# Last norms of the former unit behind later gelus, scratch stores issued by GpSimd, contraction halves outermost in each product

### Which function is being tuned?

```python
def reference(...):
    # x: (16, 4096, 1024) f32
    # attention part, one state space layer with P = 256 complex states
    n  = layernorm(x)
    Bu = einsum('blh,pht->blpt', n, B_mat)
    xs = associative_scan(2x2 recurrence, driven by F1, F2 from Bu, axis=1)
    ys = xs[..., P:, :]
    Cy = einsum('blpt,hpt->blht', ys, C_mat)
    x  = x + layernorm(Cy[..., 0] - Cy[..., 1] + n * D_vec)
    # feed-forward part, weights binarized: row mean of |w| times sign(w)
    n  = layernorm(x)
    h  = gelu(einsum('bsd,hd->bsh', n, bin(w1)) + b1)      # 1024 -> 4096
    o  = einsum('bsh,dh->bsd', h, bin(w2)) + b2            # 4096 -> 1024
    return x + layernorm(o)
```

### Which lines change?

- ScalarE: `last(u - 1, 2)` and `last(u - 1, 3)` (the fourth norm's apply of the former unit) stand behind gelus 8 and 10, not 4 and 6; in units 1 and 2 the one `last` stands behind gelu 8, not 3. `mixed(v, 2)` and `mixed(v, 3)` stand behind gelus 20 and 22, not 22 and 24. Ahead of unit 1 the three `last(0, ...)` come behind the norms 1 and 2 of later units.
- VectorE: `out(u - 1, 2)` and `out(u - 1, 3)` (the last addition, after which the rows are stored) come behind `mix(v, 1)`; `stats1(w, 2)` and `stats1(w, 3)` come earlier, between the `x1`. GpSimd's order follows.
- The stores of the weight sums are issued by GpSimd itself, behind each sum, and no longer by SyncE.
- In each of the seven products both row tiles do the first half of the contraction and then both the second, where before one tile did both halves and then the other.

```diff
--- before.py
+++ after.py
@@ -282,12 +282,6 @@
                     e.wait_ge(d_tw, 16 * 16)
                 e.dma_start(out=w1r[n % 3][:, :], in_=s_w1[a, :, :] if kind == "w" else s_t[a, b, :, :]).then_inc(
                     d_w1s[n % 3], 16)
-
-            def keep_t(hb):
-
-                e.wait_ge(gp_done, G_["T", hb])
-                e.dma_start(out=s_t[:, hb // 8, :, (hb % 8) * 512:(hb % 8 + 1) * 512].rearrange("t q j -> q t j"),
-                            in_=tst.ap().rearrange("q (t j) -> q t j", t=4)).then_inc(d_tw, 16)
 
             def turn1(w, i):
 
@@ -360,20 +354,15 @@
             turn1(2, 2)
             turn1(2, 3)
             turn3(1, 2)
-            keep_t(0)
-            keep_t(1)
-            keep_t(2)
             turn3(1, 3)
             store(0, 0)
             store(0, 1)
-            keep_t(3)
             for u in range(1, PLAIN):
                 v, w = u + 1, u + 2
                 store(u - 1, 2)
                 load_xs(v, 0)
                 store(u - 1, 3)
                 load_ring(8 * u + 3)
-                keep_t(4)
                 load_xl(w, 0)
                 load_xl(w, 1)
                 load_xs(v, 1)
@@ -381,34 +370,23 @@
...
-                keep_t(5)
...
-                keep_t(15)
...
@@ -487,7 +465,9 @@
                 e.tensor_tensor(t[1], w2q(hb + 16, 1), t[0], ALU.subtract, saturate=False).then_inc(gp_done, 1)
                 e.wait_ge(gp_done, G_.did())
                 e.tensor_tensor(t[3], w2q(hb + 16, 0), t[1], ALU.subtract, saturate=False).then_inc(gp_done, 1)
-                G_.did("T", hb)
+                e.wait_ge(gp_done, G_.did("T", hb))
+                e.dma_start(out=s_t[:, hb // 8, :, (hb % 8) * 512:(hb % 8 + 1) * 512].rearrange("t q j -> q t j"),
+                            in_=tst.ap().rearrange("q (t j) -> q t j", t=4)).then_inc(d_tw, 16)
 
             e.memset(mhalf[:, :], -0.5).then_inc(gp_done, 1)
             G_.did()
@@ -520,11 +500,11 @@
             ln(1, 2, 1)
             ln(2, 1, 1)
             ln(2, 1, 2)
-            wsum(0)
             ln(2, 1, 3)
-            ln(4, 0, 0)
             ln(1, 2, 2)
             ln(1, 2, 3)
+            wsum(0)
+            ln(4, 0, 0)
             wsum(1)
             wsum(2)
             ln(4, 0, 1)
@@ -577,11 +557,14 @@
                     ln(2, v, 1)
                     ln(3, v, 2)
                     ln(3, v, 3)
-                    ln(2, v, 2)
-                    ln(2, v, 3)
                 if w < NU:
                     ln(1, w, 2)
+                if v < NU:
+                    ln(2, v, 2)
+                if w < NU:
                     ln(1, w, 3)
+                if v < NU:
+                    ln(2, v, 3)
                 ln(4, u, 0)
                 ln(4, u, 1)
             ln(4, NU - 1, 2)
@@ -732,11 +715,11 @@
                     e.wait_ge(act_done, A_["gelu", u, 31])
                 if n in (3, 5, 6, 7):
                     e.wait_ge(dve_done, V_["S", u, {5: 1, 6: 2, 7: 3, 3: 4}[n], 3])
-                for p in range(2):
-                    for half in range(2):
-                        if n in (4, 5, 6, 7):
-                            g = ring_at(u, 8 + 2 * q + half)
-                            e.wait_ge(d_w1s[g % 3], 16 * (g // 3 + 1))
+                for half in range(2):
+                    if n in (4, 5, 6, 7):
+                        g = ring_at(u, 8 + 2 * q + half)
+                        e.wait_ge(d_w1s[g % 3], 16 * (g // 3 + 1))
+                    for p in range(2):
                         if half == 0:
                             if n == 1 and u > PLAIN:
                                 e.wait_ge(dve_done, V_["c21", u - 1, p])
@@ -1057,35 +1040,31 @@
             if NU > 2:
                 n1(2, 0)
                 n1(2, 1)
-            if NU > 1:
-                n2(1, 0)
-                n2(1, 1)
+            n2(1, 0)
+            n2(1, 1)
+            n1(2, 2)
+            n1(2, 3)
+            n2(1, 2)
+            n2(1, 3)
             last(0, 0)
-            if NU > 2:
-                n1(2, 2)
-                n1(2, 3)
-            if NU > 1:
-                n2(1, 2)
             last(0, 1)
-            if NU > 1:
-                n2(1, 3)
             last(0, 2)
             for u in range(1, NU):
                 v, w = u + 1, u + 2
                 for hb in range(32):
                     gelu(u, hb)
-                    if hb == 3 and u <= PLAIN:
+                    if hb == 8 and u <= PLAIN:
                         last(u - 1, 3)
-                    if hb in (4, 6) and u > PLAIN:
-                        last(u - 1, 2 + (4, 6).index(hb))
+                    if hb in (8, 10) and u > PLAIN:
+                        last(u - 1, 2 + (8, 10).index(hb))
                     if v < NU:
                         if hb == 13:
                             mixed(v, 0)
                         if hb == 15:
                             mixed(v, 1)
+                        if hb == 20:
+                            mixed(v, 2)
                         if hb == 22:
-                            mixed(v, 2)
-                        if hb == 24:
                             mixed(v, 3)
                     if w < NU:
                         if hb == 17:
@@ -1600,9 +1579,9 @@
                 V_.did("a2rep")
             after(V_["a2rep"])
             x1(1, 3)
-            ev(0, 0)
             stats1(2, 2)
             stats1(2, 3)
+            ev(0, 0)
             out(0, 0)
             ev(0, 1)
             for i in range(4):
@@ -1659,12 +1638,13 @@
                 if u > PLAIN:
                     c21(u - 1, 0)
                     c21(u - 1, 1)
-                    out(u - 1, 2)
-                    out(u - 1, 3)
                 sums(u, 0, 1, 2)
                 if v < NU:
                     mix(v, 0)
                     mix(v, 1)
+                if u > PLAIN:
+                    out(u - 1, 2)
+                    out(u - 1, 3)
                 if w < NU:
                     stats1(w, 0)
                     stats1(w, 1)
@@ -1675,12 +1655,15 @@
                 if v < NU:
                     mix(v, 2)
                     mix(v, 3)
+                if w < NU:
+                    stats1(w, 2)
+                if v < NU:
                     x1(v, 2)
+                if w < NU:
+                    stats1(w, 3)
+                if v < NU:
                     x1(v, 3)
                 sums(u, 2, 1, 2)
-                if w < NU:
-                    stats1(w, 2)
-                    stats1(w, 3)
                 sums(u, 3, 1, 2)
                 for g in range(4):
                     sums(u, g, 3)
```

More of the change, by code:

```diff
@@ L383, in sp_program @@
                 load_ring(8 * u + 5)
-                keep_t(5)
                 load_ring(8 * u + 6)
                 load_ring(8 * u + 7)
-                keep_t(6)
                 load_xl(w, 2)
@@ L390, in sp_program @@
                 load_ring(8 * u + 8)
-                keep_t(7)
                 load_ring(8 * u + 9)
-                keep_t(8)
                 load_ring(8 * u + 10)
-                keep_t(9)
                 turn1(w, 0)
@@ L399, in sp_program @@
                 turn3(v, 1)
-                keep_t(10)
                 turn1(w, 2)
@@ L403, in sp_program @@
                 turn3(v, 2)
-                keep_t(11)
                 turn3(v, 3)
-                keep_t(12)
                 store(u, 0)
-                keep_t(13)
                 store(u, 1)
-                keep_t(14)
-                keep_t(15)
             for u in range(PLAIN, NU):
```

### What did one profiled run look like?

The page is one execution under the profiler, slowest core; times in us unless marked ns, Lnnn a source line. Parts: engine busy times, 40 slices in busy tenths (PEclk is TensorE's granted clock), DMA queues, the critical chain, the costliest instruction groups (busy, mean ns, idle before and its releaser), DMA issues.

```text
span 2224.3 us, 31149 instructions; the slowest of 8 cores (2211.9 to 2224.3 us)
## 1 busy us (share of the span) xinstructions
PE 2021.1 (91%) x9287; PEld 940.3 (42%) x9420; DVE 1459.9 (66%) x2313; ACT 866.5 (39%) x1100; POOL 441.9 (20%) x840
## 2 busy tenths in 40 slices
PE   5678988989989899999999999999999999999997
PEld 3445533434434344444444444444444444444443
DVE  7725865475866767675866757586766767585515
ACT  6777514225152433425142342525142342514241
POOL 1110335542030212212030211212021211202101
PEclk9889998999999999999999999999999999999999
DMA  8658525333244444434354454434443444423322
GB/s 253 232 159 252 158 57 166 95 119 111 96 164 105 177 108 161 113 131 144 96 175 103 159 132 162 106 123 145 111 171 95 171 114 155 130 98 121 124 95 85
DMA packets 208868, 304.12 MB, mean 137 GB/s; under 512 B 135064, under 2 KB 143422, under 8 KB 208448
## 3 DMA queue, kind: packets, MB, share of 16 engines
q1 hardware_dynamic: 208704, 302.13, 43.8%
HBM read 228.68 MB, written 41.94 MB: 122 GB/s over the span
## 4 chain that ended last, share of the span: by engine, by line
PE 69%; DVE 14%; issue 9%; ACT 4%; POOL 2%; DMA 1%; SPq 1%; DVEq 0%; POOLq 0%; ACTq 0%
PE pb L701 32%; PE pt L763 13%; PE pc L763 13%; PE pc L672 4%; PE pb L652 3%; PE pt L618 2%; DVE u L1234 2%; ACT gel L993 2%; DVE raw L1184 1%; DVE raw L1186 1%; DVE u L1249 1%; PE pc L717 1%; POOL rsn L469 1%; DVE xs L1317 1%; DVE pool L1386 1%
## 5 line engine op out<-in xcount | busy, mean ns | idle before, releaser
L701 PE MATMUL pb<-n2fm,w1r 128*128 128x512 bf16 x4010 | 931.2, 389 | 113.3 <-ACT gel L993 104.4
L701 PEld LDWEIGHTS pb<-n2fm,w1r 128*128 128x128 fp8e4 x4096 | 406.7, 100 | 618.4 <-issue 167.2
L993 ACT ACTIVATE gel<-pb,b1col,a1col 128x512 f16<-128x512 f32 x512 | 394.3, 776 | 536.3 <-PE pb L701 535.7
L466 POOL TENSOR_SCALAR te<-mv 128x1 f32<-128x1 f32 x256 | 85.0, 332 | 1661.5 <-DVE mv L1190 1646.9
L951 ACT ACTIVATE pool<-pool,rsn 128x1024 f32<-128x1024 f32 x100 | 123.7, 1237 | 396.0 <-POOL rsn L471 385.1
L763 PE MATMUL pt<-w1r,gel 128*128 128x512 fp8e4 x896 | 197.9, 379 | 1.9 <-DVE pool L1372 1.9
L763 PE MATMUL pc<-w2r,gel 128*128 128x512 fp8e4 x896 | 198.0, 379 | 0.0
L469 POOL TENSOR_TENSOR rsn<-te,mhalf 128x1 f32<-128x1 f32 x256 | 178.5, 697 | 38.9 <-POOL te L466 1.5
L763 PEld LDWEIGHTS pt<-w1r,gel 128*128 128x128 f16 x896 | 87.5, 98 | 108.1 <-issue 2.8
L763 PEld LDWEIGHTS pc<-w2r,gel 128*128 128x128 f16 x896 | 87.7, 98 | 105.7
L672 PE MATMUL pc<-cC,ys 128*128 128x512 bf16 x496 | 120.6, 381 | 1.0 <-ACT xs L910 0.2
(11 more groups left out here) (161 smaller groups left out, 2222.2 us busy)
## 6 DMA issues: line engine op xcount, KB each, us to landing
w1r<-scr_w SPq DMA_DIRECT2D x128, 512.0 KB, 4.3
w1r<-scr_t SPq DMA_DIRECT2D x112, 512.0 KB, 3.3
xl<-x SPq DMA_DIRECT2D x60, 512.0 KB, 4.9
xs<-x SPq DMA_DIRECT2D x56, 512.0 KB, 6.3
out<-xs SPq DMA_DIRECT2D x56, 512.0 KB, 3.6
gel<-w SPq DMA_DIRECT2D x32, 512.0 KB, 6.5
wst<-w SPq DMA_DIRECT2D x24, 512.0 KB, 6.5
scr_w<-xs SPq DMA_DIRECT2D x8, 512.0 KB, 6.7
```

What stands on the lines that cost most here:

```text
L466: e.tensor_scalar(te[:, k:k + 1], mv[:, 2 * k + 1:2 * k + 2], EPS, None, ALU.add, ALU.bypass).then_inc(gp_done, 1)
L701: mm = e.matmul(pb[hb % 2][:, :], w[:, k * 512 + hbq * 128:k * 512 + (hbq + 1) * 128], n2fm[:, k * T:(k + 1) * T], start=(k == 0), stop=(k ...
L993: e.activation(gel[:, at * T:(at + 1) * T], pb[hb % 2][:, :], AF.Gelu, bias=b1col[:, at:at + 1], scale=a1col[:, at:at + 1]).then_inc(act_d ...
```

### How fast was the old version?

| what | value |
|---|---|
| median of 3 runs | 2227.38 us |
| lowest and highest of the 3 | 2225.88, 2321.73 us |
| profiled execution, time | 2225.8 us |
| profiled execution, span of the slowest core | 2224.3 us |
| the eight cores, shortest to longest span | 2211.9 to 2224.3 us |
| mean granted TensorE clock of the cores | 0.967 to 0.970 |
| TensorE busy | 2021.1 us (91%) |
| VectorE busy | 1459.9 us (66%) |
| ScalarE busy | 866.5 us (39%) |
| GpSimd busy | 441.9 us (20%) |
| mean DMA rate | 137 GB/s |

### What was expected?

The prediction took TensorE to bound the steady part, waiting for gelu results. Its terms, 91 + 11 - 69 - 3.5, gave about 30 us saved: 2197 us, range 2152 to 2224.

### Faster or slower?

New time over old: 0.9977, so close to no change.

The changed kernel takes 2222.16 us (median of 11 runs, 2218.14 the lowest), the kernel before, beside it, 2226.93 us. The ratio is 0.9977 with a 95% interval of 0.9966 to 0.9988: faster by a quarter of a per cent, about 5 us, where about 30 were forecast. Some executions show a lower granted clock on one die and take several per cent longer; the ratios leave them out, and experiment e3, whose median of 2242.82 us they raise, is read by its ratio and on core 5, of the other die.

A forecast was written before the change was run, and what follows sets the result against it.

The forecast's parts named there:

- Removing the gelu waits: Steady units: with the norms behind gelus 8 and 10, waits go, saving 7 to 8 us in 13 units, some 91.
- the bare 117.4: Steady unit: TensorE's time for 68 groups of eight matmuls at 0.216 us a matmul, about 117.4 us without waits.
- What comes back: Steady units: later additions delay stores and block 16's weight load; new wait and clock penalty, 6.3 us in 11 units, 69.
- The first units: Start of the kernel: the first units save some 11 us of waits.
- The stores of the weight sums issued by GpSimd: Before 490 us: the only stretch where these stores matter, with an effect of about 0.
- The half order: Products: the first tile of each pair ends 1.7 us later, costing about 3.5 us at the kernel's end.
- frees ring slots sooner: Products: the half order frees ring slots sooner, but no wait for the ring shows; no saving was counted.

The follow-up runs named there:

- e3: The changed kernel with only the old product order put back (one row tile does both contraction halves, then the other): ratio 0.9937 to the kernel before.

### Why the prediction missed the size

The prediction was 2197 us, 30 us saved; measured were 2222.16 us against 2226.93, a ratio of 0.9977 (0.9966 to 0.9988). The time is inside the range given, 2152 to 2224, just at its edge, and the direction is right, but the gain is a sixth of the forecast.

**The main cause.** The later place of the two norms takes a 5 us gelu wait out of each unit; the later place of the two additions on VectorE puts the same time back. Their stores stand in SyncE's queue ahead of two input loads and a ring load of weights, and in the changed kernel they are ready only 28 to 30 us into the unit. With the three loads issued ahead of the stores and nothing else altered, the changed kernel took 2135.56 us, 0.9581 of the kernel before, and a unit 119.7 us in place of 126.1. With the additions put back to their old place it took 2173.95 us (0.9757). The later norms alone, in the kernel before, gave 2180.48 us (0.9796). The Trainium skill, "Trainium Architecture — The Big Picture", section "Inside one NeuronCore", says that each engine has an instruction stream of its own and that the streams meet only at semaphores. The traces agree: SyncE issued the weight load at 1124.52 us, behind a store released by VectorE at 1122.55, though the weights' buffer had been free since block 7, some 14 us into the unit.

**Removing the gelu waits** was said to save 7 to 8 us in each of 13 units, 91 in all. The mechanism was right: gelu waits fell from 104.4 us to 17.2. The size per unit was too low: the three parts named, a wait of 5.02 us, 1.9 of lowered clock behind it and a wait of 1.6, add up to 8.5. The unit was taken as 124 us, the width of the windows I had chosen; from product 1 to product 1 it was 126.3, so 8.9 us stood above the bare 117.4. The long wait stands in 12 units, not 13.

**What comes back** was said to be 6.3 us in each of 11 units, 69 in all. This term is the step that failed. The path was named in advance (second mix, additions, stores, the load for block 16) and its size was wrong: the unit of the changed kernel again stands 8.5 us above the bare 117.4, nearly all that was removed. Of these, 4.9 are the wait at block 16 and 2.0 the lowered clock after it, and 1.3 are a wait at block 8 that was not foreseen. The load for block 8 also stands behind a store, of rows finished 10 us into the unit; in the kernel before, TensorE stood waiting for gelus at block 7 just then, and the wait could not be seen. It also moves the second mix, so that the load for block 16 went out at 31.5 us and not at 29.8, and took 5.7 us to land with the DMA engines full, inside the 3.2 to 6.7 us of the forecast. Over 12 units the two kernels differ by 1.2 us in total, where 91 less 69, or 22, were forecast: this is 21 of the 25 us by which the gain fell short.

**A second arm was missed outright.** The input loads stand behind the same stores, and VectorE waits 5 us for them. In the changed kernel the weight wait hides it. With the weight load alone moved ahead the time was 2213.1 us: the weight wait of 5 us was replaced by a gelu wait of 4.5 at block 23, because the third norm came late.

**The first units** were said to save 11 us, and product 1 of unit 2 did start 11.3 us sooner on the slowest core (531.4 against 542.7) and 13.9 sooner in the mean of the eight cores. **The stores of the weight sums issued by GpSimd** were said to give about 0, and this was wrong: with SyncE issuing them again the changed kernel took 2214.08 us, and that product started 6.8 us sooner still in the mean of the cores. So the 11 us are a larger gain from the other edits to the first units less a loss from these stores, and that the number came out is luck. Which of the new orders (ScalarE, VectorE, GpSimd) gives the gain was not tested.

**The half order** (both row tiles do the first half of the contraction, then both the second) was said to cost 3.5 us at the end. The stretch behind the last product 1 grew from 62.7 us to 67.0 on the slowest core (65.3 and 65.4 on two of the eight), and with one row tile done after the other again it was 62.6. Of the 4.4 us, 1.7 are a longer wait in front of the last product (2.68 against 0.95), as forecast, and 1.7 the lowered clock behind it (8.75 us for its 32 matmuls against 7.07), which was not; on those two cores the same 2.68 us wait is followed by 7.07. One unit earlier the same wait is there once more, and the stretch takes 106.4 to 107.4 us in the changed kernel; with the old product order put back it takes 105.0 to 105.2 on three of the four cores read, though 106.6 on the slowest. By the times the order costs about 9 us in all (0.9937 against 0.9977); the rest was not traced. That it frees ring slots sooner brought nothing that a trace shows.

### What carries over to other kernels?

When an operation is moved, follow what it releases through every in-order queue: a store that becomes ready later also delays each load issued behind it, and loads whose buffers are free belong ahead of stores that still wait. Where a removed wait is replaced by one of equal length, don't conclude that the time is bound elsewhere before all loads behind the same store have been moved together: here one of them gave 0.3%, all three 4%. Measure the period of a loop from one start to the next of the same instruction, and when a long wait is to go, look for shorter ones that it hides.

### What was not expected of the hardware?

- A long wait of TensorE costs more than its length, a short one does not. After the wait of 4.88 us the clock is granted at 0.50 for the next 3 us, the lower of its two levels (1.2 and 2.4 GHz), and two groups of eight take 5.47 us instead of 3.45. After waits of 1.2 to 1.6 us in these kernels the next eight matmuls take their usual 1.89 us. In between it went both ways: in the changed kernel the last product's 32 matmuls, behind a wait of 2.68 us on both cores, took 8.75 us on the slowest core and 7.07 on core 2; in the kernel before, eight matmuls took 2.85 us after a wait of 2.04. The Trainium skill, "TensorE: Matmul & The Clock Gate", section "Part 1: The HAM clock gate", gives the gate these two levels; the stretch granted at 0.50 agrees with the lower one.
- A load of the same size lands later the more is issued just ahead of it: 5.7 us behind two stores and two loads, and 7.7 and 8.4 us for the next two weight loads, behind two more loads of rows, with the DMA engines at a share of 1.00 to 1.03 and 366 to 421 GB/s, against a median of 3.6 in the same unit.
- Sixteen stores of 256 KB issued by GpSimd cost more than the same from SyncE. The page shows them on another queue, and the trace shows 0.84 us of GpSimd for one:

```profile
q0 software_dynamic: 1280, 4.20, 0.6%
```

```profile
347.26 0.84 POOL L469 DMA_DIRECT2D scr_t<-tst  x1 [0.65 <-POOL tst L467]
```

GpSimd is busy for 481.2 us against 468.6 with SyncE issuing them. In 14 of the 16 cases it also waits for its own last sum before it issues, 9.0 us together, and the norms of units 0 and 1 stand in the same stream. That these delays are the 7 us was not tested.
